# Two small transfers move to SyncE's queue, and a head reordering moves from a transpose to the copy behind it

## The diff under test

Two DMA issues of each slot move from ScalarE's program to SyncE's: the row sums (`sums_spread`) and the reciprocals (`shares_in`), with their waits. In SyncE's loop the first stands at the head of the slot, the second before the loads of kst and qst. Apart from that, the transpose of the context now writes its PSUM bank in plain order, and ScalarE's copy to `vt` does the reordering of head and dimension, with a strided write.

```diff
@@ SyncE
+            def sums_spread(g):
+                sp.wait_ge(l_saved, g + 1)
+                if g >= 2:
+                    sp.wait_ge(r_whole, g - 1)
+                sp.dma_start(l_wide[g % 2][:], l_sb[g % 2][0:P:HD, :].rearrange("h (c q) -> h c q", c=LW)
+                             ).then_inc(l_ld[g % 2], 16)
+
+            def shares_in(g):
+                sp.wait_ge(r_ready, g + 1)
+                if g >= 2:
+                    sp.wait_ge(s_done, s_turn["r", g - 2])
+                for part in range(2):
+                    sp.dma_start(r_rows[g % 2][HPG * part:HPG * part + HPG, :].bitcast(F32
+                                 ).rearrange("h (c q) -> h c q", c=LW),
+                                 r_hl[g % 2][:, part, :].bitcast(F32)).then_inc(r_ld[g % 2], 16)
+
             for s in range(-3, SLOTS):
+                if live(s - 3):
+                    sums_spread(s - 3)
                 if live(s - 1):
                     maxima_in(s - 1)
...
                 if live(s - 5):
                     rows_out(s - 5)
+                if live(s - 3):
+                    shares_in(s - 3)
                 if live(s + 2):
@@ ScalarE
-                nc.scalar.activation(vt[g % 4][:].rearrange("p c m -> p (c m)"), t_at(k)[:], ACT.Copy).then_inc(t_free, 1)
+                nc.scalar.activation(vt[g % 4][:].rearrange("p c (h d) -> p c d h", h=HPG),
+                                     t_at(k)[:].rearrange("p (c d h) -> p c d h", c=NC4, h=HPG),
+                                     ACT.Copy).then_inc(t_free, 1)
...
                     if c == 1 and s >= 0 and live(s + 2):
                         keys_high(s + 2)
-                    if c == 1 and live(s - 3):
-                        sums_spread(s - 3)
...
-                    if c == NC4 - 1 and live(s - 3):
-                        shares_in(s - 3)
@@ TensorE
                 for q in range(NC4):
-                    heads = bank[:, P * q:P * q + P].rearrange("p (h d) -> p d h", h=HPG)
-                    done = nc.tensor.transpose(heads, ct[g % 4][:, P * q:P * q + P], ident[:])
+                    done = nc.tensor.transpose(bank[:, P * q:P * q + P], ct[g % 4][:, P * q:P * q + P], ident[:])
                 done.then_inc(t_done, 1)
```

More of the change, by code:

```diff
@@ L473, in sums_out @@
                 nc.scalar.activation(o_sb[g % 2][:], ps_o[:], ACT.Copy).then_inc(o_saved, 1)
[L475 to L489, removed]
             def row_turned(g):
```

## What the kernel has to compute

```python
# x, ctx: (16, 256, 512); klen: (16,)
q = layernorm(x)                                  # over the last axis
s = log(klen) / (8 * log(20))                     # one number for each batch element
attn = softmax(s * einsum('bhdq,bhdk->bhqk', q, ctx))      # 8 heads of 32 channels
x = x + einsum('bhqk,bhdk->bhdq', attn, ctx)
# then: top-2 routing over 8 experts, relu(z @ w1[e]) @ w2[e] with z = layernorm(x), gates, and the sum
```

## Baseline

| what | value |
|---|---|
| time, median of 3 runs | 2176.69 us (2164.31 to 2179.72) |
| the profiled execution, its own time | 2179.72 us |
| its span in the trace | 2178.0 us |
| TensorE busy in the whole span | 2104.8 us (97%) |
| TensorE busy, 100 to 300 / 300 to 500 / 500 to 700 us | 193.59 / 194.85 / 189.42 us of 200 |
| VectorE busy in the same stretches | 158.99 / 153.86 / 138.92 us |
| ScalarE busy in the same stretches | 126.29 / 121.80 / 103.30 us |
| share of the DMA engines in the same stretches | 0.76 / 0.74 / 0.60 |
| TensorE busy, 900 to 2178 us | 1262.22 us of 1278 |
| qst loads (256 KB) from issue to landing, median | 7.6 us (from qhi), 8.9 us (from qlo) |

### Profiler output for the unedited kernel

The page is one execution under the profiler, slowest core; times in us unless marked ns, Lnnn a source line. Parts: engine busy times, 40 slices in busy tenths (PEclk is TensorE's granted clock), DMA queues, the critical chain, the costliest instruction groups (busy, mean ns, idle before and its releaser), DMA issues. The chain is left out here.

```text
span 2178.0 us, 27112 instructions
## 1 busy us (share of the span) xinstructions
PE 2104.8 (97%) x10179; PEld 1522.7 (70%) x10179; DVE 1000.8 (46%) x1908; ACT 701.1 (32%) x1216; POOL 473.4 (22%) x593
## 2 busy tenths in 40 slices
PE   3999999999999999999999999999999999999997
PEld 1455545545548888878888887888888788888775
DVE  5777877887765434234324423423432342343211
ACT  1666656665652223113212212311311231132110
POOL 3334434443422111110301201031030102101101
PEclk9999999999999999999999999999999999999999
DMA  9776868687735435213513612523441252251101
GB/s 147 160 175 170 175 139 187 168 181 164 150 114 165 113 77 129 51 22 93 122 20 78 154 22 59 125 50 44 114 97 25 56 134 53 48 126 29 17 6 20
DMA packets 183895, 216.61 MB, mean 99 GB/s; under 512 B 39731, under 2 KB 111419, under 8 KB 183740
## 3 DMA queue, kind: packets, MB, share of 16 engines
q1 hardware_dynamic: 154128, 173.21, 35.0%
q0 software_dynamic: 22240, 37.92, 8.9%
q10 hardware_dynamic: 7372, 3.42, 0.7%
HBM read 113.93 MB, written 68.29 MB: 84 GB/s over the span
## 5 line engine op out<-in xcount | busy, mean ns | idle before, releaser
L1604 DVE SCALAR_TENSOR_TENSOR hlo<-ps_h,hhi 128x512 fp32r<-128x512 f32 x256 | 177.1, 692 | 930.7 <-ACT hhi L1481 874.7
L1481 ACT ACTIVATE hhi<-ps_h 128x512 fp32r<-128x512 f32 x256 | 153.6, 600 | 1125.2 <-PE ps_h L1745 1102.1
L1743 PE MATMUL ps_h<-xhi,w1hi 128*128 128x512 f32 x1024 | 404.5, 395 | 2.7 <-PEq L1330 1.6
L1762 PE MATMUL ps_y<-w2hi,hhi 128*128 128x512 f32 x1024 | 404.2, 395 | 0.7 <-DVE hlo L1604 0.7
L1763 PE MATMUL ps_y<-w2lo,hhi 128*128 128x512 f32 x1024 | 403.5, 394 | 1.1 <-issue 1.1
L1764 PE MATMUL ps_y<-w2hi,hlo 128*128 128x512 f32 x1024 | 403.7, 394 | 0.0
L1745 PE MATMUL ps_h<-xhi,w1lo 128*128 128x512 f32 x1024 | 403.7, 394 | 0.0
L1744 PE MATMUL ps_h<-xlo,w1hi 128*128 128x512 f32 x1024 | 403.4, 394 | 0.0
L683 DVE TENSOR_REDUCE nmax<-ps_s 128x1 f32<-128x512 f32 x512 | 333.3, 678 | 127.7 <-PE ps_s L1104 126.7
L460 ACT ACTIVATE probs<-ps_t 128x512 f32<-128x512 f32 x504 | 266.0, 605 | 144.5 <-PE ps_t L1050 127.9
L1743 PEld LDWEIGHTS ps_h<-xhi,w1hi 128*128 128x128 f32 x1024 | 192.2, 188 | 49.4 <-issue 4.2
(11 more groups left out here) (202 smaller groups left out, 1990.5 us busy)
## 6 DMA issues: line engine op xcount, KB each, us to landing
raw<-in_L_ffn_w SPq DMA_DIRECT2D x128, 512.0 KB
qst<-qhi SPq DMA_DIRECT2D x64, 256.0 KB, 7.6
xin<-dispatched SPq DMA_DIRECT2D x60, 256.0 KB, 5.8
kst<-khi SPq DMA_DIRECT2D x52, 256.0 KB, 6.7
xt<-in_x SPq DMA_DIRECT2D x32, 256.0 KB, 3.0
ct<-in_ctx SPq DMA_DIRECT2D x32, 256.0 KB, 4.2
qst<-qlo SPq DMA_DIRECT2D x32, 256.0 KB, 8.9
xres<-in_x SPq DMA_DIRECT2D x32, 256.0 KB, 4.7
```

The lines of the kernel that those rows point to most:

```text
L1481: nc.scalar.activation(hhi[k % 2][:], ps_h[k % 3][:], ACT.Relu).then_inc(hhi_ready, 1)
L1604: nc.vector.scalar_tensor_tensor(hlo[k % 2][:], ps_h[k % 3][:], 0.0, hhi[k % 2][:].bitcast(F32), ALU.max, ALU.subtract).then_inc(h_ready, 1)
L1743: nc.tensor.matmul(to, w1hi[:, c, fs], xhi[n % 2][:, c, :], start=(c == 0), stop=False)
L1762: nc.tensor.matmul(ps_y[b][:], hhi[k % 2][:, bs], w2hi[:, f, :], start=(f == 0), stop=False)
```

## Forecast, written ahead of the run

Only TensorE's idle time in the attention stage, 22.1 us from 100 to 700 us, was taken as winnable. The terms 12.8 + 2 - 4 gave 11 us less, so 2166 us, range 2146 to 2184 us.

## Timing with the edit

The kernel now needs 0.52% more time.

The changed kernel takes 2181.64 us (median of 19 runs, 2169.89 to 2189.81), the kernel before 2167.2 us (median of 19, 2162.41 to 2179.72). The ratio is 1.0052 with a 95% interval of 1.0037 to 1.0067: the change made the kernel about 0.5% (11 us) slower.

A forecast was written before the change was run, and what follows sets the result against it.

The forecast's parts named there:

- TensorE wins nothing from the plain transposes.: Attention stage, TensorE's transposes: 273 ns with the strided write as without it, so no gain for TensorE.
- ScalarE's copy may get slower, but that engine has slack.: Attention stage, ScalarE's copy taking over the strided write: perhaps slower, absorbed by slack, no term in the sum.
- The waits for the reciprocals (r_rows) vanish, minus 12.8 us.: Attention stage, TensorE's matmuls waiting for r_rows in 7 places: the wait vanishes in most, minus 12.8 us.
- The probabilities come earlier, minus 2 us.: Attention stage, ScalarE no longer issues three transfers of 0.56 us a slot: probabilities less late, perhaps 2 us won.
- Given back: the row sums queue behind the qst loads on SyncE's queue, 4 us.: Attention stage, row sums behind qst loads landing 8.9 us after issue: VectorE waits more in many slots, 4 us lost.
- The strongest way to the other side: Attention stage: row sums land 1 to 2 us behind large loads in all 29 slots, TensorE waits 29 us; 2193 us.

## Afterwards

### Why the prediction was wrong

The forecast was 2166 us, 11 us less than the 2176.69 us then known. The time of 2181.64 us lies inside the range of 2146 to 2184 us, but partly by luck: those 2176.69 us, a median of three executions, were 9.5 us above the 2167.2 us that 19 executions give. Against these the kernel became 0.52% slower, 11 us the other way. The chance of 0.73 for a time within 1% was well placed; the direction was wrong. Taking the change apart shows two halves:

- **ScalarE's longer copy to `vt` is the main cause: it holds a PSUM bank that TensorE needs.** The reordering alone, with the transfers left on ScalarE, made the kernel 0.35% slower (1.0017 to 1.0053), 7.6 us, two thirds of the loss. The copy went from 592 to 1095 ns, and TensorE's weight loads wait for it 14 to 15 us in 30 places. Doubling ScalarE's contiguous copy with nothing else changed cost 0.28% (1.0009 to 1.0048) and showed the same wait (14.5 us in 30 places).
- **The two transfers cost more than they save.** Together, without the reordering, they cost 0.21% (1.0003 to 1.0040). The reciprocals' transfer moved by itself cost 0.59%, the row sums' by itself 0.07% (0.9988 to 1.0026). The reciprocals' two issues stand in front of SyncE's six large loads, and this place is part of the cause: two added issues of constants in the same place cost 1.16%, the same two behind the loads 0.63%. With issues ahead of the loads, moved or added, the DMA engines are busy 0.81 to 0.83 of the time from 100 to 500 us, without them or with them behind 0.74 to 0.76, for the same 167 to 173 GB/s.

Step by step:

- *TensorE wins nothing from the plain transposes.* Right: 273 ns before and after. The Trainium skill, page "Advanced Engine Details and Errata", section "PSUM Cachelines", says that a non-contiguous access pattern slows matmuls down a good deal; for these 128x128 fp32 transposes the measurement disagrees and decides.
- *ScalarE's copy may get slower, but that engine has slack.* This is the step that failed: the sum put the copy at nothing, and it cost 7.6 us when measured alone. ScalarE is busy 65% of the time between 100 and 500 us in the changed kernel, and still the half microsecond came through: the slack of an engine over a stretch isn't the slack of one instruction. With three banks in the ring, the third matmul behind the turned context can't start before the copy has released its bank. The traces account for some 3 us of this: the shortest slots grew from 17.9 to 18.1 us, the longer kind stayed at 18.5 us. Where the rest goes is open. The Trainium skill, page "Advanced Engine Details and Errata", section "SBUF Cachelines", says that SBUF has lines of 16 bytes and that going to another line with each access costs. The new write steps by 128 bytes, and the trace agrees, 592 ns to 1095 ns.
- *The waits for the reciprocals (r_rows) vanish, minus 12.8 us.* They did vanish in every trace with the reciprocals on SyncE. But the size came from one execution that was the slowest of 19. In another of the same kernel the matmuls' waits were 7.0 us instead of 12.8, and all waits for r_rows 17.9 us instead of 29.7. What was there to win was smaller.
- *The probabilities come earlier, minus 2 us.* They didn't. From 100 to 650 us TensorE's matmuls and weight loads for the products waited 22.9 us for them before (20.0 and 2.9) and 22.1 us after (19.3 and 2.8). The copy now keeps ScalarE half a microsecond longer in each slot.
- *Given back: the row sums queue behind the qst loads on SyncE's queue, 4 us.* VectorE's wait did grow, from 2.0 and 0.5 us in the two traces of before to 6.6 and 4.5 us in the two of after. The reason given was wrong, or not enough. Moved alone to the same queue, the row sums cost nothing that shows, and left on ScalarE's queue they were waited for longest, 10.3 us with the reciprocals issued ahead of SyncE's loads and 11.0 us with constants there. What shifted the loads was the other transfer: its two issues take 1.3 us of SyncE in each slot. The prediction saw these issues only as earlier reciprocals, never as later loads. The Trainium skill, page "DMA: Bandwidth & Descriptors", section "Issuing engines are not separate DMA queues", says that transfers started by different engines run on the same 16 DMA engines and interleave; the 10.3 us of waiting on a queue of its own agree with that.
- *The price of a wait.* The sum priced waits at their own length and had no term for TensorE's clock. With both transfers moved, one wait of VectorE of 1.81 us left TensorE idle for 1.25 and 0.32 us, after which its granted clock was 0.50 for 6 us; the slot took some 5 us more. In 30 timed executions of the changed kernel the mean granted clock ran from 0.990 to 0.997, and the time followed it: 2172 to 2178 us at 0.995, 2183 to 2186 us at 0.992.
- *The strongest way to the other side* was told as row sums that land late in every slot, 2193 us. The mechanism was half of what happened, in 5 to 10 of 29 slots rather than in all, and the copy was missing from it.

How much the clock takes can be read from all timed executions. The table has the mean of the granted clocks, of the kernel before in the executions taken beside each kernel, and the time that the difference is worth (an estimate: the difference times 2170 us).

| what was changed | slower by, us | mean clock, before and changed | worth, us |
|---|---|---|---|
| the whole change | 11 | 0.9954, 0.9935 | 4 |
| the reordering alone | 7.6 | 0.9954, 0.9947 | 1.5 |
| ScalarE's contiguous copy made twice | 6.1 | 0.9945, 0.9950 | -1 |
| both transfers alone | 4.6 | 0.9954, 0.9930 | 5 |
| the reciprocals' transfer alone | 13 | 0.9945, 0.9901 | 10 |
| the row sums' transfer alone | 1.5 | 0.9938, 0.9948 | -2 |
| two issues of constants ahead of the loads | 25 | 0.9938, 0.9890 | 10 |
| the same two behind the loads | 14 | 0.9951, 0.9926 | 5 |

The copy costs by itself, with the clock nearly as before. Most of what the moved transfers cost goes with a lower clock, and under half of what the added constants cost. That the late work lowers the clock is not shown by this, only that the two come together.

What stays open: how the 0.21% of the transfers divides into loss by shifted loads and gain from the waits for r_rows; why two added transfers behind the loads still cost 0.63%; and what decides whether the clock falls, since an idle time of 2.49 us was not followed by it in the kernel before. Both traces of the changed kernel are of executions (2172.56 and 2167.84 us) well below its median, so none shows where a usual one loses its 11 us.

### What to carry to other kernels

Before work is moved to an engine with spare time, look for the buffer that the instruction holds and who needs that buffer next; the ring of three banks gave the answer here, the engine's busy share didn't. Before an issue is moved to another queue, look at what stands behind it there: a small transfer of no weight can shift large ones, and these can hit a third party on another queue. And take the size of a gain from more than one execution where the spread of the times is as large as the gain.

### What the runs showed that was not expected

- An fp32 copy of 128x512 from PSUM by ScalarE takes 592 ns with a contiguous write to SBUF and 1095 ns with a write that steps by 32 elements. The same step in TensorE's write to PSUM costs a transpose nothing.
- Idle time of TensorE of 1.25 and 0.32 us, a microsecond apart, was followed by 6 us at a granted clock of 0.50. In the kernel before, after an idle time of 4.26 us, the granted clock from 300.0 to 303.4 us was 0.57; after one of 2.49 us it stayed at 1.00 from 530 to 540 us.
- Two issues for 16 KB in a slot of 18 us, read by nobody, slowed a kernel by 1.16% (six executions). The median landing of the qst loads (256 KB) from qlo went from 8.8 to 9.5 us with them ahead of the loads.
